# Zeros beside v: one GpSimd operation before the first transfers, or four behind them

### What does this kernel compute?

```python
x = x + attention(adaln(x, c), mask, qkv_w, proj_w, proj_b)     # 16 heads of 8 channels
x = x + mlp(adaln(x, c), w1, b1, w2, b2)                        # silu(x1) * x2 @ w2, 512 wide
# adaln: x / rms(x) * norm_w * scale(c) + shift(c)
# scale(c) = clip(silu(c) @ scale_w.T + scale_b + 1, 0.1, 10); shift(c) = silu(c) @ shift_w.T + shift_b
# attention: softmax(q k^T / sqrt(8), masked keys at -inf) @ v, heads concatenated, then a projection
```

### What was edited?

The one zero fill of 128x4096 in POOL's list (L424) goes. Behind POOL's last `first_k_stack`, ahead of the loop over half batches, come four fills of 128x1024, one for each pair of batches, each with a count on a new semaphore `s_zeros`. `p_times_v` waits for 9 instead of 10 on `s_const`, and at the first quarter of every even batch for the count of its pair on `s_zeros`.

```diff
+        s_zeros = sem("s_zeros")
...
             nc.gpsimd.memset(heads[:, :, D:VW], 1.0).then_inc(s_const, 1)
-            nc.gpsimd.memset(heads[:, :, VW:V_WINDOW], 0.0).then_inc(s_const, 1)
...
             for j in range(1, 3):
                 first_k_stack(1, j)
+            for c in range(NC):
+                window = heads[:, c * BC * KT * H:(c + 1) * BC * KT * H, VW:V_WINDOW]
+                nc.gpsimd.memset(window, 0.0).then_inc(s_zeros, 1)
             for k in range(HALVES):
...
                     if q == 0:
-                        pe.wait_ge(s_const, 10)
+                        pe.wait_ge(s_const, 9)
+                    if quad == 0 and b % BC == 0:
+                        pe.wait_ge(s_zeros, b // BC + 1)
```

### Where does the old version spend its time?

How to read it: one execution, slowest core, us unless ns; L and a number is a source line. 1 busy time by engine, 2 the same in 40 slices (tenths; PEclk the granted TensorE clock), 3 DMA queues, 4 the chain that set the end, 5 groups by cost and what they waited for, 6 DMA issues and landing times.

```text
span 182.8 us, 3686 instructions
## 1 busy us (share of the span) xinstructions
PE 152.2 (83%) x1312; PEld 78.4 (43%) x1312; DVE 142.0 (78%) x234; ACT 134.2 (73%) x251; POOL 86.2 (47%) x134
## 2 busy tenths in 40 slices
PE   7277976687896999989889897989789985998992
PEld 7076523352333343423332332332224863785870
DVE  8955699564896999988699887897232956987993
ACT  7216986214786989897799976999976699699550
POOL 8901950981867133454463774217200443554750
PEclk9957999957999999999999999999999999999999
DMA  4920646244520227342103012012120300010103
GB/s 112 269 114 18 206 131 172 62 117 114 168 79 0 65 64 220 109 139 75 47 2 110 12 63 59 5 59 59 62 59 4 95 20 2 0 57 0 57 4 115
DMA packets 15336, 14.28 MB, mean 78 GB/s; under 512 B 2718, under 2 KB 14422, under 8 KB 15318
## 3 DMA queue, kind: packets, MB, share of 16 engines
q1 hardware_dynamic: 13910, 13.12, 24.0%
q0 software_dynamic: 1408, 0.93, 1.9%
HBM read 4.34 MB, written 3.15 MB: 41 GB/s over the span
## 4 chain that ended last, share of the span: by engine, by line
PE 41%; DVE 17%; ACT 14%; issue 14%; POOL 9%; DMA 3%; SPq 0%; DVEq 0%; ACTq 0%; POOLq 0%
ACT p_exp L995 10%; PE bank L708 9%; PE bank L623 6%; DVE neg_max L1146 6%; POOL gated_lo L526 5%; PE bank L689 4%; DVE sig L1064 3%; PE bank L595 2%; PE bank L558 2%; PE bank L570 2%; DMA o_den<-o_rows 2%; PE bank L581 2%; PE bank L663 2%; PE bank L654 2%; POOL q_stack L490 2%
## 5 line engine op out<-in xcount | busy, mean ns | idle before, releaser
L1146 DVE TENSOR_REDUCE neg_max<-bank 128x2 f32<-128x512 f32 x128 | 81.8, 687 | 10.2 <-PE bank L623 9.2
L995 ACT ACTIVATE p_exp<-bank 128x512 f32<-128x512 f32 x128 | 69.2, 594 | 9.6 <-PE bank L689 8.4
L708 PE MATMUL bank<-p_exp,v_all 128*25 128x256 f32 x512 | 40.3, 388 | 0.6
L623 PE MATMUL bank<-k_stack,q_stack 62*128 62x256 bf16 x256 | 25.6, 276 | 9.4 <-DVE neg_max L1146 7.3
L526 POOL TENSOR_TENSOR gated_lo<-rs,gated_hi 128x512 fp32r<-128x512 f32 x14 | 18.2, 1303 | 28.5 <-ACT gated_hi L1020 27.3
L490 POOL DMA_DIRECT2D q_stack<-max_rows x32 | 17.7, 556 | 29.1 <-ACT max_rows L944 22.9
L689 PE MATMUL bank<-q_stack,k_stack 64*128 64x256 bf16 x256 | 25.4, 273 | 4.0 <-ACT p_exp L995 3.8
L623 PEld LDWEIGHTS bank<-k_stack,q_stack 62*128 62x128 bf16 x256 | 8.4, 94 | 34.6 <-DVE neg_max L1146 28.6
L689 PEld LDWEIGHTS bank<-q_stack,k_stack 64*128 64x128 bf16 x256 | 11.2, 95 | 12.2 <-ACT p_exp L995 7.8
L708 PEld LDWEIGHTS bank<-p_exp,v_all 128*25 128x25 f32 x512 | 9.4, 102 | 15.7 <-ACT p_exp L995 8.0
L758 PE MATMUL bank<-h_hi,w_parts 128*128 128x512 f32 x32 | 13.0, 407 | 1.6 <-DVE rs L1270 1.4
(11 more groups left out here) (117 smaller groups left out, 229.2 us busy)
## 6 DMA issues: line engine op xcount, KB each, us to landing
q_stack<-parts SPq DMA_DIRECT2D x18, 128.0 KB
k_stack<-parts SPq DMA_DIRECT2D x18, 128.0 KB
o_rows<-o_sb SPq DMA_DIRECT2D x8, 256.0 KB, 2.1
o_num<-o_rows SPq DMA_DIRECT2D x8, 128.0 KB, 2.5
o_den<-o_rows SPq DMA_DIRECT2D x8, 128.0 KB, 3.3
out_t<-o_num SPq DMA_DIRECT2D x8, 128.0 KB, 1.9
back<-back_w SPq DMA_DIRECT2D x1, 832.0 KB, 7.8
x_sb<-x_t SPq DMA_DIRECT2D x3, 256.0 KB, 5.3
```

The lines of the kernel that those rows point to most:

```text
L623: mm = nc.tensor.matmul(scores[r][:, t * N:(t + 1) * N], q_stack[rows, c % STACKS, g, at + t * 128:at + (t + 1) * 128], k_stack[rows, c % ...
L708: mm = nc.tensor.matmul(bank[32 * j:32 * j + V_WINDOW, 6 + b % 2, half * N:(half + 1) * N], v_all[:, b, t, :, :].rearrange("p h w -> p (h ...
L995: nc.scalar.activation(p_exp[:, u % 4, par, :, :], bank[:, RING + v % RING, :].rearrange("p (t q) -> p t q", t=KT), ACT.Exp, scale=D ** -0 ...
L1146: nc.vector.tensor_reduce(out=neg_max[:, k % 2, :, par, g], in_=bank[:, n % RING, :].rearrange("p (t k) -> p t k", t=KT), axis=AX.X, op=AL ...
```

### What were the times without the change?

| | us |
|---|---|
| median of 3 runs | 184.6 (183.41 to 184.76) |
| profiled execution, its own time | 184.62 |
| its span, first to last instruction | 182.8 |
| PE / DVE / ACT / POOL busy in the span | 152.2 / 142.0 / 134.2 / 86.2 |

### Did it help?

Faster: a run takes 3.9% less time than it did.

The changed kernel took 177.32 us (median of 4 runs, 176.59 to 180.53) beside 184.39 us of the kernel before: a ratio of 0.9611, 95% interval 0.9542 to 0.9681. Six more runs of it, beside eleven of the kernel before on one chip, had medians of 178.92 (176.83 to 179.71) and 183.68 (180.76 to 184.91), with a ratio of 0.9796 (0.9707 to 0.9886). The ratios leave out runs more than 1.5% above the fastest of their kernel; the medians hold them all. The two intervals do not overlap, so the size of the gain is known only as some 2 to 4%. The forecast was 181.0, with a range of 179.0 to 183.2: the direction was right, the forecast gain too small.

What follows compares the result with a forecast made beforehand. It took the first 10 us to wait for `sig`, held by POOL's long fill. From the profiled 184.62 it took 3.56 for the release and 0 for fills and clock: 181.06, so 181.0 for the median, range 179.0 to 183.2.

Steps and rivals of the forecast that it cites:

- The order of coming: DVE and POOL at the start: turns go to whichever asked first, so `sig` would have run at 4.67.
- no gain: Rival: at the start, something other than the long fill held `sig` to 9.5; 184.6 us, chance 0.08.
- The release: At the start: without the long fill, `sig` ends near 5.94 when POOL runs dry, 3.56 us earlier.
- What lasts: Behind the conditioning matmul: everything starts on semaphores, so the whole 3.56 us carries to the end of the span.
- the front weights: Ahead of the conditioning matmul: they land at 5.2, 1.3 us ahead of need, and do not hold it.
- The four fills: Behind POOL's last transfer: 3.7 to 4.0 us inside 4.70 us of idle time, 0.7 to spare, no cost.
- DVE under them: DVE's maxima and the norm L1103 beside the moved fills: taken as 0 us lost, L1103 bounded by 1.2.
- PE's waits: PE's added waits at the first product with v: the fills end 18 us ahead of it in old time.
- The rival in which the fills hold DVE: DVE under the moved fills loses the whole 3.7 to 4.0 us there; 184.9 us, chance 0.06.
- I take 0 here: PE's clock at the start: the upper level comes no sooner in the list than before, 0 us gained.
- the early one: Rival: PE runs at 2.4 GHz from 6.5 on, 1.2 us more gained, 179.8 us; chance 0.25.
- the later: Rival: clock fall at 36 to 38 us missed (179.1) or come once more (183.1); chance 0.06, half each way.

Runs made afterwards that it cites:

- POOL's wait: Kernel before, with a wait of POOL on its own earlier fills ahead of the long fill, left in its old place: 183.90 us, one run.
- four ahead: Kernel before, with the long zero fill cut into four fills of 128x1024 at the old place, ahead of the transfers: 183.94 us, ratio 0.9957.
- long first: Kernel before, with the long fill moved ahead of `ones` and the other short fills in POOL's start list: 183.28 us, one run.
- POOL held: Changed kernel, with POOL waiting ahead of `ones` until DVE's comparison of the flags is through: 177.76 us, ratio to the kernel before 0.9754.
- one fill behind: Changed kernel, with one fill of 128x4096 instead of four, at the new place behind the last transfers: 179.43 us, ratio 0.9681.
- kernel before with the matmuls: Kernel before, with seven unused matmuls on PE ahead of the scores of unit 7: 183.30 us, ratio 1.0012 to the one without.
- both fills: Kernel before, with the long fill kept and the four fills written behind the transfers as well: 184.59 us, ratio 1.0093.
- PE kept busy early: Kernel before, with nine further unused matmuls (18 instructions) on PE ahead of the conditioning matmuls: 184.81 us, ratio 1.0108.

### Why was the prediction right and wrong?

**The mechanism was right.** `sig` was what the first 10 us waited for, the long fill held it, and moving the fill let it go. The order of coming, on which "no gain" stood, is out by the long fill placed first and by POOL's wait: there `sig`, asked for ahead of five fills, was let in only after two of them or more.

**The release was mis-placed.** The step "if `sig` is let go when POOL runs dry" gave 5.94 and 3.56 us. It was let go at 5.31, 4.19 us earlier than before: here DVE got a turn between two of POOL's operations. The premise, that it got none while POOL had its next operation ready, fell with three traces (changed kernel, four ahead, long first). The term was 0.63 us too small.

**What lasts, and the front weights: right.** In every profile of the changed kernel the first scores came earlier by 4.19 us or more. With POOL held, the conditioning matmul starts at 5.28, just behind the landing of `front`, put at 5.2; `cond` is done at 5.14 there, so the two come together.

**The four fills, DVE under them, PE's waits: right.** 3.80 us against 3.7 to 4.0, 0.75 us to spare against 0.7, L1108 at 0.68, maxima at 0.63 each; the first eight matmuls with v take 0.56 us of the chain, as before. The rival in which the fills hold DVE is out: not one operation under them was longer. But no TENSOR_SCALAR between SBUF tensors lay there, the only form of DVE operation that these traces show held. The 0 for L1103 was taken from a row of maxima, another form, so that it came out was in part luck.

**The clock was the step that failed.** "I take 0 here" was wrong twice in the profiled run: 0.84 us up to the first scores and 2.85 from there to the first product. Term by term: 184.62 - 4.19 - 0.84 - 2.85 = 176.74, and the run took 176.59. Of the 0.84, `keep_clock` and the first query and key pairs give 0.80 in the two chains.

The argument for 0 was that the upper level comes more than 6 us after PE begins to work, "no sooner in the list than before". In the changed kernel's first profile it came at about 10.4, 4.5 us after the start of the conditioning matmul and ahead of the first queries; in its second, ahead of `keep_clock`, and there the first scores come 5.79 us earlier than before, 1.6 more than `sig`. The reading under it does not hold either: no row shows PE slower for the printed fall from 1.00 to 0.50 at 9.4, since the matmuls of `keep_clock` at the start of the kernel before took 421 ns under 1.00, as those under 0.50 did.

Each of the two terms had its rival, the early one put at 1.2 us and the later at an estimated 2, against 2.85; but the range took them one at a time, and both can go the same way with the stall. The later one is not the change's: the fall comes in some runs and not in others of the same changed kernel (second profile 178.76 us with it, first 176.59 without), and it is gone from the profile of the kernel before with matmuls in the wait. Over the ten runs of the changed kernel the median is 178.5, still under the low end, though four of the ten lie within the range. So part of the profiled run's gain is the luck of its clock.

With the fall in both profiles (one fill behind, kernel before) the first product comes 5.17 us earlier and the span is 5.2 shorter; with it in neither (changed kernel, kernel before with the matmuls) it is 5.15 at the product and 6.2 in the span. Of this the release is 4.2; the rest is the first queries at a higher level and some shorter waits behind them, and in the second pair the unexplained 1 us behind the product.

**Open:** which of POOL's ready operations DVE must let pass (`sig` let two of four pass in the changed kernel, three of five with the long fill first, all five in the kernel before, and seven of eight with four fills ahead); what sets the place of the clock's rises and falls from run to run; the 0.6 us behind 48 us in the kernel with both fills; and the 1 us behind the first product in the kernel before with the matmuls.

### What carries over to other kernels?

A tiny vector operation with a duration of microseconds may be a wait: look at what GpSimd was doing at its end. Then move the long fill to where the vector engine has no operation of the form that was held (here TENSOR_SCALAR between SBUF tensors), rather than holding or cutting it in its place, since there the stall went on to the next such operation. Where a change moves PE's idle times, sum the clock's terms together with the main one and put the range around their joint ends. And where runs of one kernel differ by 2%, compare profiles with the same falls of the clock, mark by mark, and read the level from the length of like matmuls where the print may not be a measurement.

### What did the runs show of the hardware?

A DVE operation can wait while GpSimd runs operations that came later: `sig`, asked for at 4.46, let five of them pass and ended at 9.50. What GpSimd has ready behind an operation bears on whether the waiting one is let in at its end: with the long fill ready, `sig` waited to 9.50; with a wait in front of that fill and all else alike, to 5.30 (one trace with the wait; 9.50 to 9.55 in the four traces without it).

Not every DVE operation was held beside a GpSimd fill. TENSOR_SCALAR between SBUF tensors was (`sig` 5.04 us for 0.24, the flags' comparison 4.72 for 0.27, `any_diag` 3.14 for 0.22). Maxima out of PSUM (0.63 us each), the norm with two inputs in SBUF (0.68) and the reduction of the flags (0.41) took as long as without a fill.

The printed clock of 1.00 ahead of the first change is no measurement: the changed kernel's first matmuls of 128x128 took 421 ns under it, the duration of those at 0.50, where the same matmuls at the upper level, behind `sig` in its second profile, took 275. With PE kept busy early, the one profile prints falls near 23.6, 37 and 153 us instead of 9.4 and 36.8, and no time was saved.
